# Centred second-layer and output weights, fused residual passes, routing products taken from x, one activation-table set, and exponent bits in the routing iteration

## The chip, the cores and the metric

The kernel runs on one core of a Trainium2 chip. A core has five engines with a queue each: PE (matrix products), DVE (vector), ACT (activation functions, copies), POOL (vector work beside DVE) and SP (here it only issues DMAs). Each queue runs in order, and engines wait for each other through semaphores. The metric is the device time of one execution in microseconds (us), the median of several executions.

## The reference

One transformer layer on x of shape (8, 512, 128), in 32-bit floats:

```
x = x + layernorm(attention(layernorm(x)))          # 16 differential heads, two softmaxes each
x = x + layernorm(ffn(layernorm(x)))

ffn(x):   light = gelu(rms(x, g_l) @ w1_l + b1_l) @ w2_l + b2_l          # 64 hidden, all tokens
          s = x @ routing_token;  b = -relu(s)
          50 times: a = 0.1*log(8) - 0.1*logsumexp((s + b)/0.1);  b = -relu(s + a)
          scores = exp((s + a + b)/0.1);  take the 128 highest of each row's 512
          heavy = gelu(rms(x, g_h) @ w1_h + b1_h) @ w2_h + b2_h          # 512 hidden, chosen tokens
          return light + heavy at the chosen tokens
layernorm(y) = (y - mean(y)) / sqrt(var(y) + 1e-5)                       # over the 128 features
```

Both additions to x take a layernorm of what the block made, so a constant added to all features of a token falls out again.

## The kernel before

The program is four blocks, with a barrier of all engines between them. A tile is 128 tokens by 128 features; a row of the batch has 4 tiles, 8 rows make 32 tiles, and "half 0" and "half 1" are rows 0 to 3 and 4 to 7.

1. Loads, the transposes of the weights (L203 to L259).
2. Projections to q, k and v, split into three bf16 parts and written to scratch in DRAM (L327 to L485). At its end DVE prepares weights (L383 to L394); SP issues the DMAs one after the other.
3. Attention, 8 rows of 8 head pairs (L612 to L965): PE makes scores, ACT takes their exponentials (L877), POOL masks, PE multiplies with v. The last row also starts the norm of the heads: ACT makes the inverse root as Ln and then Exp (`head_roots`, L534), each with its own table load (ACT_TABLE_LOAD).
4. Output projection, both layernorms, routing and the two-layer network (L1046 to L1449). This is where nearly all of the change is.

In block 4 the order on each queue is written out by hand. DVE: statistics of the projected rows `ao` (`attention_stats`), their normalising (`attention_norm`, 16 tiles a half, L1315), POOL adds each row to x (L1060); then statistics of x (`input_stats`), the normalised and rms-scaled `xr` (`input_norm`, again L1315), and one product and sum per tile with the routing token (`routing_scores`, L1356). PE transposes the 32 scores columns (L1275), and DVE and ACT iterate on 8 partitions of 512: 49 steps on DVE (L1394), in groups of 13, 13, 13 and 10, and before each group a rebase, in which ACT takes a logarithm (L1182), DVE makes z (L1388) and ACT takes its exponential f (L1176). Then DVE takes the 128 highest by 16 rounds of MAX and MATCH_REPLACE (L1409, L1410).

Beside the routing PE and ACT run the network: per row five first-layer matmuls (L1266), the gelus (L1149), and the second layers (L1242 light, L1251 heavy); ACT copies them out (`ff_copy`, L1137). `gelus(b)` of one row stands between two rebases on ACT's queue, and PE makes the transposes of the scores after row 1's first layer. POOL adds the heavy bias (L1064). At the end DVE and POOL weight the heavy rows and add the light ones (L1430, L1070, L1073), DVE takes statistics of the sum (L1304), DVE and ACT normalise it (L1315, L1112), POOL and DVE add x (L1078, L1447), and SP stores (L1291).

## Time and profile before

| | |
|---|---|
| median of 3 executions | 885.75 us (882.6 to 885.84) |
| the profiled execution, its own time | 884.21 us |
| its span, first to last instruction | 882.4 us |
| busy: PE, DVE, ACT, POOL | 702.9, 692.6, 543.7, 399.4 us |
| block 1 and 2 | 0 to 103.9 us of the span |
| block 3, attention | 103.9 to 687.0 us |
| block 4 up to the first step of the iteration | 687.0 to 769.35 us |
| iteration and choice of the 128 | 769.35 to 844.66 us |
| the end | 844.66 to 882.4 us |

The 1.8 us between the profiled execution's time and its span lie around the first and the last instruction. A row of a timeline begins with the start and the length of an instruction or of a run of equal ones (xN); in square brackets stands how long the engine was idle before it, and what ended that. SPq is SP issuing DMAs, PEld the load of stationary operands.

### The profile page before, as it was taken

The page shows a single profiled execution, that of the slowest core. Times are in us where ns is not written, and L with a number is a line of the kernel's source. Part 1 is how long each engine was busy: PE and PEld are TensorE (multiplying, and loading weights), DVE is VectorE, ACT ScalarE, POOL GpSimd, SP SyncE. Part 2 cuts the span into 40 slices and gives each one's busy share as a digit, 9 for nine tenths or more (in the row PEclk, how much of TensorE's full clock was granted, in tenths as well). Part 3 has the DMA queues.
Part 4 walks back from the last instruction along what each step waited for, and adds up shares of the span by engine and source line. Part 5 has one row for each costly group of instructions (what it writes and reads, how often), then busy time and mean ns, then how long its engine had stood idle before and what let it go on. Part 6 is the DMA issues. An engine that isn't in the chain of part 4 may idle for free. (4 is left out here: it accounts for less than half of the span.)

```text
span 882.4 us, 24386 instructions
## 1 busy us (share of the span) xinstructions
PE 702.9 (80%) x7456; PEld 415.7 (47%) x7456; DVE 692.6 (78%) x1787; ACT 543.7 (62%) x1009; POOL 399.4 (45%) x975
## 2 busy tenths in 40 slices
PE   1867399999989989998998998999987756498910
PEld 1434265555545544554554554555542752366700
DVE  6674587889878877886986896889861589688997
ACT  1654126777757776775775775777776455477514
POOL 4464224556545554553653554555546322001143
PEclk9998658999989998997997997999989788699955
DMA  4799941221221221221221222122000000000003
GB/s 125 272 405 408 377 99 42 67 62 51 68 69 45 60 54 45 66 67 34 58 66 46 58 58 64 45 67 53 21 2 2 1 1 0 1 1 0 2 0 95
DMA packets 67658, 67.38 MB, mean 76 GB/s; under 512 B 10017, under 2 KB 58210, under 8 KB 67554
## 3 DMA queue, kind: packets, MB, share of 16 engines
q1 hardware_dynamic: 67554, 65.90, 23.8%
q8 instruction: 77, 1.26, 0.6%
q14 instruction: 27, 0.22, 0.1%
HBM read 33.23 MB, written 31.72 MB: 74 GB/s over the span
## 5 line engine op out<-in xcount | busy, mean ns | idle before, releaser
L906 DVE TENSOR_REDUCE nmax<-psum 128x1 f32<-128x512 f32 (+3 forms) x768 | 408.9, 593 | 79.8 <-PE psum L750 78.8
L877 ACT ACTIVATE probs<-psum 128x512 f32<-128x512 f32 x640 | 347.9, 597 | 156.7 <-PE psum L778 155.0
L683 POOL TENSOR_SCALAR_AFFINE_SELECT probs<-probs 128x256 f32<-128x256 f32 (+1 forms) x448 | 188.1, 440 | 220.3 <-ACT probs L877 220.1
L746 PE MATMUL psum<-k_st,q_st 48*128 48x512 bf16 (+3 forms) x1024 | 267.3, 319 | 15.4 <-DVE psum L956 13.8
L778 PE MATMUL psum<-q_st,k_st 51*128 51x512 bf16 (+3 forms) x1024 | 220.0, 311 | 22.4 <-issue 16.6
L748 PE MATMUL psum<-diag_r,diag_l 64*128 64x128 bf16 x1024 | 209.8, 227 | 0.0
L750 PE MATMUL psum<-diag_r,diag_l 64*128 64x64 bf16 x1024 | 187.2, 195 | 0.0
L795 PE MATMUL psum<-probs,v_aug 128*17 128x512 f32 (+3 forms) x2048 | 171.8, 456 | 1.2 <-POOL probs L683 1.2
L750 PEld LDWEIGHTS psum<-diag_r,diag_l 64*128 64x128 bf16 x1024 | 102.8, 101 | 42.8 <-issue 7.6
L778 PEld LDWEIGHTS psum<-q_st,k_st 51*128 51x128 bf16 x1024 | 70.0, 96 | 91.2 <-ACT probs L877 41.8
L748 PEld LDWEIGHTS psum<-diag_r,diag_l 64*128 64x128 bf16 x1024 | 100.4, 98 | 7.7 <-issue 1.1
L746 PEld LDWEIGHTS psum<-k_st,q_st 48*128 48x128 bf16 x1024 | 89.3, 95 | 30.5 <-DVE psum L956 14.2
L795 PEld LDWEIGHTS psum<-probs,v_aug 128*17 128x17 f32 x2048 | 48.6, 99 | 85.7 <-issue 75.8
L811 PE MATMUL psum<-ident,o_t 128*128 128x128 f32 x256 | 42.8, 292 | 21.0 <-ACT nrow L860 19.4
L860 ACT COPY nrow<-psum 12x512 bf16<-12x512 bf16 x64 | 35.7, 558 | 31.7 <-PE psum L764 31.7
L337 POOL TENSOR_TENSOR probs<-res,probs 128x512 bf16<-128x512 f32 x32 | 36.4, 1167 | 37.1 <-ACT probs L436 37.1
L1064 POOL TENSOR_TENSOR heavy<-heavy,b 128x512 f32<-128x512 f32 x8 | 11.3, 1408 | 88.4 <-ACT heavy L1137 88.4
L411 PE MATMUL psum<-xn_t,w_qkv 128*128 128x512 f32 x64 | 35.8, 711 | 15.0 <-ACT xn_t L432 15.0
L1266 PE MATMUL psum<-xr_t,w1g 128*128 128x512 f32 (+1 forms) x80 | 41.2, 645 | 7.8 <-ACT hid L1149 6.2
L1394 DVE SCALAR_TENSOR_TENSOR key<-f,tt 8x512 f32<-8x512 f32 x49 | 37.1, 756 | 6.8 <-ACT f L1176 5.3
L811 PEld LDWEIGHTS psum<-ident,o_t 128*128 128x128 f32 x256 | 28.0, 145 | 30.5 <-issue 22.9
L362 DVE TENSOR_TENSOR res<-psum,probs 128x512 f32<-128x512 f32 x32 | 21.5, 689 | 25.5 <-ACT probs L444 25.5
(159 smaller groups left out, 875.0 us busy)
## 6 DMA issues: line engine op xcount, KB each, us to landing
q_st<-q_scratch SPq DMA_DIRECT2D x128, 96.0 KB, 2.3
k_st<-k_scratch SPq DMA_DIRECT2D x128, 96.0 KB, 2.4
q_scratch<-probs SPq DMA_DIRECT2D x16, 384.0 KB, 4.3
k_scratch<-probs SPq DMA_DIRECT2D x16, 384.0 KB, 4.1
v_scratch<-v_out SPq DMA_DIRECT2D x8, 544.0 KB, 5.5
v_aug<-v_scratch SPq DMA_DIRECT2D x64, 68.0 KB, 1.9
q_scratch<-probs SPq DMA_DIRECT2D x16, 256.0 KB, 4.3
k_scratch<-probs SPq DMA_DIRECT2D x16, 256.0 KB, 4.1
```

Of the source, the lines that this page charges most:

```text
L337: nc.gpsimd.tensor_tensor(parts[:, s, i, slot(i, 2), :], res[:, i, :], parts[:, s, i, 1, :], ALU.subtract).then_inc(s_low, 1)
L683: ins = nc.gpsimd.affine_select(out=v, in_=v, compare_op=ALU.is_ge, fill=0.0, base=0, pattern=[[0, v.shape[1]], [1, P]], channel_multiplie ...
L746: nc.tensor.matmul(bank[:, a * w:(a + 1) * w], q_st[r0:r0 + KR, s, qb * P:w], k_st[r0:r0 + KR, s, 0:w], start=True, stop=False)
L748: nc.tensor.matmul(bank[:, (a + 1) * w - P:(a + 1) * w], diag_l[r0:r0 + 64, 0, :], diag_r[r0:r0 + 64, 0, :], start=False, stop=False)
L750: ins = nc.tensor.matmul(bank[:, (a + 1) * w - 64:(a + 1) * w], diag_l[r0:r0 + 64, 1, :], diag_r[r0:r0 + 64, 1, 64:P], start=False, stop=True)
L778: ins = nc.tensor.matmul(bank[:, col:col + N - kb * P], k_st[r0:r0 + KM, s, kb * P:(kb + 1) * P], q_st[r0:r0 + KM, s, kb * P:N], start=Tru ...
L795: ins = nc.tensor.matmul(psum[32 * c:32 * c + HV, PV_BANK, kb * P:N], v, probs[:, p % 2, g, bank, col:col + N - kb * P], start=(kb == 0), ...
L811: ins = nc.tensor.transpose(psum[:, OT_BANK, t * P:(t + 1) * P], o_t[:, t * P:(t + 1) * P], ident[:, :])
L877: nc.scalar.activation(probs[:, p % 2, g, j % 2], psum[:, exp_bank(p, j), :], ACT.Exp, scale=SCALE).then_inc(s_prob, 1)
L906: nc.vector.tensor_reduce(nmax[:, p % 2, qb, combos[0]:combos[-1] + 1:2], bank[:, 0:len(combos) * w].rearrange("p (a n) -> p a n", n=w), A ...
L1266: nc.tensor.matmul(psum[0:m, BANK_HID[n % 4], :], w1g[:, w0:w0 + m], xr_t[:, b % 2, :], start=True, stop=True).then_inc(s_hid, 1)
L1394: last = nc.vector.scalar_tensor_tensor(out=key[:, 0, :], in0=f[:, :], scalar=K_ROUTE ** k, in1=tt[:, k:k + 1].to_broadcast([B, N]), op0=A ...
```

## The change

The products and the result are the same; where they are made differs.

- **Centred weights.** DVE takes the mean over the output features out of the columns of `w_o`, of the second-layer weights and of both second-layer biases, in block 2. What comes out of these products then has mean zero per token, and its layernorm needs only a scale.
- **Fused residual passes.** `x = ao * scale + x` is one DVE instruction per tile (`attention_added`) for six rows; POOL makes rows 1 and 5 in two. At the end the variance comes from sums of squares (4 rows on ACT, 4 on DVE), and scale and addition of x are one DVE instruction per tile.
- **Routing products from x.** The sums with the routing token are taken of x itself (`routing_dots`) and corrected by mean and scale afterwards; `xr` goes from DVE to ACT (`xr_rows`), row by row between the gelus.
- **Heavy bias by matmul.** The bias is one more row of stationary-times-moving in PE's heavy sum, against the ones that stand under the light hidden layer; POOL's eight additions go.
- **One table set.** ACT loads one set that holds Ln and Exp at its start and again after each run of gelus.
- **Exponent bits.** In the first four rebases DVE takes the exponent of the sum by a shift of its bits and adds it to beta; the mantissa starts the next group. Ln remains before the choice.

```diff
@@ block 2, DVE
-                nc.vector.tensor_scalar(w_o[:, :, :], w_o[:, :, :], o_scale[:, 0:1], None, ALU.mult)
+                link(nc.vector.tensor_scalar(w_o[:, :, :], w_o[:, :, :], o_scale[:, 0:1], None, ALU.mult))
+                link(nc.vector.tensor_reduce(w_o_mean[:, :], w_o[:, :, :], AX.X, ALU.add))
+                link(nc.vector.tensor_scalar(w_o_mean[:, :], w_o_mean[:, :], 1.0 / D, None, ALU.mult))
+                nc.vector.tensor_tensor(w_o[:, :, :], w_o[:, :, :], w_o_mean[:, :, None].to_broadcast([P, 2, P]),
+                                        ALU.subtract)
...
@@ block 4, ACT
-                for b in half(1):
+                out_rows(HALF_ROWS)
+                layer_norm(0, 0)
+                for b in half(1)[1:]:
                     out_rows(b)
                 layer_norm(1, 0)
                 layer_norm(0, 1)
+                xr_rows(0)
+                xr_rows(1)
                 xr_copy(0)
+                layer_norm(1, 1)
                 gelus(0)
+                xr_rows(2)
                 gelus(1)
-                layer_norm(1, 1)
+                nc.scalar.preload_act_table_set(LOG_EXP)
+                xr_rows(3)
 
                 act.wait_ge(s_r, 1)
                 nc.scalar.activation(e[:, :], z[:, :], ACT.Exp, accum_out=zsum[:, :]).then_inc(s_ra, 1)
-                act.wait_ge(s_ra, 1)
-                nc.scalar.activation(ts[:, :], zsum[:, :], ACT.Ln).then_inc(s_ra, 1)
                 done = 2
                 for r in range(REBASES):
-                    act.wait_ge(s_r, 2 + 2 * r)
+                    act.wait_ge(s_r, 2 + r)
                     nc.scalar.activation(f[:, :], z[:, :], ACT.Exp).then_inc(s_ra, 1)
                     for b in range(done, min(done + GELUS_BESIDE[r], B)):
+                        xr_rows(b + 2)
                         gelus(b)
...
@@ block 4, PE: the heavy sum, and the wait of the scores' transposes
                     for t in range(QB):
+                        nc.tensor.matmul(psum[:, BANK_HEAVY, t * P:(t + 1) * P],
+                                         hid[0:LIGHT + 1, b % 2, 0, t * P:(t + 1) * P],
+                                         w2l[:, 1, :], start=True, stop=False)
                         for c in range(HC):
...
-                        pe.wait_ge(s_u, 1)
+                        pe.wait_ge(s_u, 2)
@@ block 4, DVE: the order, and the rebase
                 attention_stats(0)
-                attention_norm(0)
+                attention_added(0)
                 input_stats(0)
                 attention_stats(1)
-                input_norm(0)
-                attention_norm(1)
-                routing_scores(0)
+                routing_dots(0)
+                input_scales(0)
+                attention_added(1)
                 input_stats(1)
-                input_norm(1)
-                routing_scores(1)
+                routing_dots(1)
+                input_scales(1)
...
+                def rebase(total):
+                    link(nc.vector.tensor_scalar(expo[:, :], total.bitcast(I32), 23, None, ALU.logical_shift_right))
+                    link(nc.vector.scalar_tensor_tensor(out=beta[:, :], in0=expo[:, :], scalar=LN2, in1=beta[:, :],
+                                                        op0=ALU.mult, op1=ALU.add))
...
@@ block 4, DVE: the end
+                for h in range(2):
+                    for b in half(h):
+                        routed_sum(b)
+                    for b in half(h)[1::2]:
+                        ins = squares(b)
...
+                    for b in half(h):
+                        for i in range(b * QB, (b + 1) * QB):
+                            ins = nc.vector.scalar_tensor_tensor(out=heavy[:, i, :], in0=heavy[:, i, :],
+                                                                 scalar=vr[:, 0, i:i + 1], in1=x[:, i, :],
+                                                                 op0=ALU.mult, op1=ALU.add)
```

How this stands on the queues. First ACT in block 4, from the roots of half 0 of x and half 1 of `ao` (vl and vr are logarithm and root) to the gelus of row 1; before:

```order
L1096 ACT_TABLE_LOAD
L1096 ACTIVATE vr<-vl 128x16
L1132 COPY xr_t<-psum 128x512
L1149 ACT_TABLE_LOAD
L1149 ACTIVATE hid<-psum,b1c 64x512
L1149 ACTIVATE hid<-psum,b1c 128x512 x4
L1132 COPY xr_t<-psum 128x512
L1149 ACTIVATE hid<-psum,b1c 64x512
L1149 ACTIVATE hid<-psum,b1c 128x512 x4
L1132 COPY xr_t<-psum 128x512
L1088 ACT_TABLE_LOAD
L1088 ACTIVATE vl<-vg 128x16 x2
```

and now, from the same place:

```order
L1102 ACTIVATE vr<-vl 128x16
L1138 ACTIVATE xr<-x,shift,vt 128x128 x8
L1144 COPY xr_t<-psum 128x512
L1094 ACTIVATE vl<-vg 128x16 x2
L1102 ACTIVATE vr<-vl 128x16
L1100 ACTIVATE vr<-vl,shift_col 128x16
L1161 ACT_TABLE_LOAD
L1161 ACTIVATE hid<-psum,b1c 64x512
L1161 ACTIVATE hid<-psum,b1c 128x512 x4
L1144 COPY xr_t<-psum 128x512
L1138 ACTIVATE xr<-x,shift,vt 128x128 x4
```

The roots of half 1 of x (`vl<-vg x2`) stood behind the gelus of rows 0 and 1 and now stand ahead of both, and the xr tiles stand on this queue.

Second, ACT in one group of the iteration, from f of one rebase to f of the next; before:

```order
L1176 ACTIVATE f<-z 8x512
L1137 COPY light<-psum 128x512
L1137 COPY heavy<-psum 128x512
L1149 ACT_TABLE_LOAD
L1149 ACTIVATE hid<-psum,b1c 64x512
L1149 ACTIVATE hid<-psum,b1c 128x512 x4
L1132 COPY xr_t<-psum 128x512
L1182 ACT_TABLE_LOAD
L1182 ACTIVATE ts<-tt 8x1
L1176 ACT_TABLE_LOAD
```

and now:

```order
L1192 ACTIVATE f<-z 8x512
L1138 ACTIVATE xr<-x,shift,vt 128x128 x4
L1149 COPY light<-psum 128x512
L1149 COPY heavy<-psum 128x512
L1161 ACT_TABLE_LOAD
L1161 ACTIVATE hid<-psum,b1c 64x512
L1161 ACTIVATE hid<-psum,b1c 128x512 x4
L1144 COPY xr_t<-psum 128x512
L1197 ACT_TABLE_LOAD
```

One table load and the logarithm are gone, four xr tiles have come in behind f.

Third, DVE at a rebase, from the last group's end to the next group's steps; before:

```order
L1402 SCALAR_TENSOR_TENSOR beta<-ts,beta 8x1
L1388 TENSOR_SCALAR z<-u,beta 8x512
L1390 MEMSET tt 8x1
L1394 SCALAR_TENSOR_TENSOR key,tt<-f,tt 8x512 x13
L1402 SCALAR_TENSOR_TENSOR beta<-ts,beta 8x1
```

and now:

```order
L1429 TENSOR_SCALAR expo<-tt 8x1
L1430 SCALAR_TENSOR_TENSOR beta<-expo,beta 8x1
L1444 TENSOR_SCALAR z<-u,beta 8x512
L1435 TENSOR_SCALAR tt<-tt 8x1
L1449 TENSOR_SCALAR beta<-beta 8x1
L1453 SCALAR_TENSOR_TENSOR key,tt<-f,tt 8x512 x13
```

DVE has one instruction more ahead of z and two behind it, and no longer waits for ACT's logarithm (ts) first.

## Rows read from the trace of the kernel before

**Rows 1.** Span and clock of the core; then the page's chain, by engine.

```profile
core 0: 882.4 us, clock 0.890
DVE 17%; PE 2%; ACT 2%; issue 1%; POOLq 0%; POOL 0%; DVEq 0%; ACTq 0%
```

**Rows 2.** Timeline, end of block 2: start us, length us, engine, line, operation [idle<-releaser].

```profile
103.92 0.48 DVE L956 MEMSET psum<- 128x512 f32 x1 [8.81 <-PEq L319]
```

**Rows 3.** Timeline, last row of attention, ACT's table loads and PE.

```profile
653.33 1.28 ACT L537 ACT_TABLE_LOAD   x1
...
657.63 0.60 PE L778 MATMUL psum<-q_st,k_st 51*128 51x512 bf16 x1 [3.23 <-ACT probs L877]
...
658.16 2.33 PE L795 MATMUL psum<-probs,v_aug 128*17 128x512 f32 x16
...
666.58 1.27 PE L795 MATMUL psum<-probs,v_aug 128*17 128x512 f32 x16
```

**Rows 4.** Timeline, block 4, DVE and ACT ahead of the iteration.

```profile
710.45 0.18 DVE L148 TENSOR_TENSOR vt<-vr 128x16 f32<-128x16 f32 x1 [1.81 <-ACT vr L1096]
...
711.29 7.09 DVE L1315 TENSOR_SCALAR ao<-ao,mv,vr 128x128 f32<-128x128 f32 x16
...
729.10 4.19 DVE L1315 TENSOR_SCALAR xr<-x,mv,vt 128x128 f32<-128x128 f32 x16
...
752.99 0.19 DVE L148 TENSOR_TENSOR vt<-vr 128x32 f32<-128x32 f32 x1 [2.11 <-ACT vr L1094]
```

**Rows 5.** The chain in order of time, first and last of 15 routing sums.

```profile
758.61 0.20 DVE ao L1356
...
761.59 0.20 DVE ao L1356
```

**Rows 6.** Timeline, PE in block 4; then one stretch: busy by engine, PEclk.

```profile
762.35 1.02 PE L1275 MATMUL psum<-ident,u_col 128*8 128x128 f32 x4 [16.95 <-DVE u_col L1374]
...
787.11 3.74 PE L1251 MATMUL psum<-w2h,hid 128*128 128x128 f32 x32
790.78 3.85 PE L1266 MATMUL psum<-xr_t,w1g 128*64 128x512 f32 x8
...
735.00:738.00 3.00, 3.00 (x7) 1.25 (x6) 3.00 (x7) 1.36 (x2) 2.10 (x2) 0.72 0.00 0
```

**Rows 7.** Timeline, DVE in the iteration: steps, and the rebase between two groups.

```profile
769.35 0.68 DVE L1394 SCALAR_TENSOR_TENSOR key<-f,tt 8x512 f32<-8x512 f32 x1 [1.22 <-ACT f L1176]
...
770.79 1.63 DVE L1394 SCALAR_TENSOR_TENSOR key<-f,tt 8x512 f32<-8x512 f32 x1
...
780.11 0.47 DVE L1388 TENSOR_SCALAR z<-u,beta 8x512 f32<-8x512 f32 x1
...
781.93 0.68 DVE L1394 SCALAR_TENSOR_TENSOR key<-f,tt 8x512 f32<-8x512 f32 x1 [1.35 <-ACT f L1176]
```

**Rows 8.** Timeline, ACT in the last group of the iteration.

```profile
806.34 0.63 ACT L1176 ACTIVATE f<-z 8x512 f32<-8x512 f32 x1
...
807.93 1.28 ACT L1149 ACT_TABLE_LOAD   x1
809.23 2.98 ACT L1149 ACTIVATE hid<-psum,b1c 64x512 f32<-64x512 f32 x5
...
815.24 0.20 ACT L1182 ACTIVATE ts<-tt 8x1 f32<-8x1 f32 x1 [1.27 <-DVE key L1394]
```

**Rows 9.** Timeline, from the choice to the end.

```profile
843.80 0.59 PE L1283 MATMUL psum<-ident,sel 8*128 8x8 f32 x4 [3.72 <-DVE sel L1417]
...
844.66 4.97 DVE L1430 SCALAR_TENSOR_TENSOR heavy<-heavy,wcol,light 128x128 f32<-128x128 f32 x4
...
858.22 1.14 DVE L1430 SCALAR_TENSOR_TENSOR heavy<-heavy,wcol,light 128x128 f32<-128x128 f32 x4
...
866.84 3.17 ACT L1112 ACTIVATE heavy<-heavy,nm,vr 128x128 f32<-128x128 f32 x8
...
874.15 3.45 POOL L1078 TENSOR_TENSOR heavy<-heavy,x 128x512 f32<-128x512 f32 x1 [0.68 <-DVE heavy L1315]
```

More of the change, by code:

```diff
@@ L8 @@
 U32 = mybir.dt.uint32
+I32 = mybir.dt.int32
 ALU = mybir.AluOpType
@@ L1105, in layer_norm, with squares @@
                     rsqrt(pairs).then_inc(s_rsq[k], 1)
-                def normed(h):
-                    act.wait_ge(s_nm, h + 1)
-                    for b in half(h)[1::2]:
-                        for i in range(b * QB, (b + 1) * QB):
-                            ins = nc.scalar.activation(heavy[:, i, :], heavy[:, i, :], ACT.Identity,
-                                                       scale=vr[:, 0, i:i + 1], bias=nm[:, i:i + 1])
-                        ins.then_inc(s_on[1], 1)
+                def squares(b):
+                    act.wait_ge(s_y, b + 1)
+                    for i in range(b * QB, (b + 1) * QB):
+                        ins = nc.scalar.activation(light[:, i, :], heavy[:, i, :], ACT.Square, accum_out=ss[:, i:i + 1])
+                    ins.then_inc(s_sqr, 1)
                 def a_copy(b):
@@ L1128, in out_rows, with xr_rows @@
                                    psum[:, BANK_OP, :]).then_inc(s_opc, 1)
+                def xr_rows(b):
+                    act.wait_ge(s_xs, b // HALF_ROWS + 1)
+                    for i in range(b * QB, (b + 1) * QB):
+                        ins = nc.scalar.activation(xr[:, i, :], x[:, i, :], ACT.Identity,
+                                                   scale=vt[:, 0, i:i + 1], bias=shift[:, i:i + 1])
+                    ins.then_inc(s_xr, 1)
                 def xr_copy(b):
@@ L1189, in _ @@
                 ff_copy(B - 1)
+                nc.scalar.preload_act_table_set(LOG_EXP)
                 for h in range(2):
+                    for b in half(h)[::2]:
+                        squares(b)
                     layer_norm(2, h)
-                for h in range(2):
-                    normed(h)
             @block.tensor
@@ L1341, in input_stats, with routing_dots, input_scales @@
                       .then_inc(s_ln[1], 1)
-                def input_norm(h):
+                def routing_dots(h):
+                    for i in range(HT * h, HT * (h + 1)):
+                        ins = nc.vector.tensor_tensor_reduce(out=ao[:, i, :], in0=x[:, i, :], in1=route_row[:, :],
+                                                             scale=1.0, scalar=0.0, op0=ALU.mult, op1=ALU.add,
+                                                             accum_out=dots[:, i:i + 1])
+                    link(ins)
+                    s = tiles(h)
+                    link(nc.vector.scalar_tensor_tensor(out=dots[:, s], in0=mv[:, s, 0], scalar=route_sum[:, 0:1],
+                                                        in1=dots[:, s], op0=ALU.mult, op1=ALU.add))
+                def input_scales(h):
                     dve.wait_ge(s_rsq[1], h + 1)
@@ L1349, in input_norm @@
                                                         in1=vr[:, 1, s], op0=ALU.mult, op1=ALU.mult))
[L1350 to L1359 removed]
+                    nc.vector.scalar_tensor_tensor(out=shift[:, s], in0=mv[:, s, 0], scalar=-1.0, in1=vt[:, 0, s],
+                                                   op0=ALU.mult, op1=ALU.mult).then_inc(s_xs, 1)
@@ L1432, in routed_sum, with squares @@
                                                              in1=light[:, i, :], op0=ALU.mult, op1=ALU.add)
+                    ins.then_inc(s_y, 1)
+                def squares(b):
+                    dve.wait_ge(s_y, b + 1)
+                    for i in range(b * QB, (b + 1) * QB):
+                        ins = nc.vector.tensor_tensor_reduce(out=light[:, i, :], in0=heavy[:, i, :], in1=heavy[:, i, :],
+                                                             scale=1.0, scalar=0.0, op0=ALU.mult, op1=ALU.add,
+                                                             accum_out=ss[:, i:i + 1])
+                    return ins
+                for h in range(2):
+                    for b in half(h):
+                        routed_sum(b)
+                    for b in half(h)[1::2]:
+                        ins = squares(b)
                     link(ins)
-                for h in range(2):
-                    half_stats(heavy, h, routed_sum).then_inc(s_ln[2], 1)
+                    dve.wait_ge(s_sqr, HALF_ROWS // 2 * (h + 1))
+                    nc.vector.tensor_scalar(vg[:, 0, tiles(h)], ss[:, tiles(h)], 1.0 / D, LN_EPS, ALU.mult, ALU.add)\
+                      .then_inc(s_ln[2], 1)
                 for h in range(2):
```

176 lines of the change are left out of this document (92 added, 84 removed).

## Prediction

> **What bounds the kernel now.** I read first the chain of waits that ended last [rows 1]: four fifths of what it names is DVE, and nearly all of that lies behind attention, in a row of short DVE passes with ACT in between. Attention itself is not changed but for two table loads, so I read only where these stand in its last row [rows 3], and whether DVE has room at the end of block 2 [rows 2]. Then come the timelines of block 4 in order of time: the passes ahead of the iteration [rows 4, 5], PE beside them [rows 6], the iteration itself on DVE [rows 7] and on ACT [rows 8], and the end [rows 9]. The reader is to see in each which engine the others wait for, since only that one's time counts. The sum is made against the profiled execution's 884.21 us, whose span is 882.4.
>
> **Block 2.** DVE gets some fifteen instructions more, among them a sum and a subtraction over the 512 columns of the heavy weights, each near the 0.7 us of a 512-column pass on DVE [rows 7]; with the small ones I put them at 4 to 5 us. DVE sits idle for 8.81 us ahead of the barrier, which SP's DMAs hold [rows 2]. That hides them; if the cover went, 5 us would be the price. Two table loads that go in block 1 and two in block 2 are off the path for the same reason. Cost 0.
>
> **Attention.** The head roots load two tables of 1.28 us each; behind them PE waited 3.23 us for ACT's next exponentials [rows 3]. Both loads go: 2.57 us. PE came out of that wait slower: 16 products took 2.33 us, a pair later the same took 1.27 [rows 3], so 1.06 us more go with the wait. I take 3.6 us; between 0 (POOL or PE holds the pair anyway) and 4.7 (the score products of the same stretch were slow as well).
>
> **Block 4 up to the iteration, DVE's part.** Four steps.
> - DVE waited 1.81 us for ACT's first root [rows 4]; the load between Ln and Exp goes (1.28), and the head roots of row 7, two loads on ACT among the copies of the projected rows, no longer push these back. But the root now stands behind row 4's copy. I take 1.7, between 0.5 and 2.8.
> - Normalising 16 tiles took 7.09 us beside POOL's additions; the same instruction on 16 tiles took 4.19 without POOL [rows 4]. So three POOL additions stopped DVE for 2.9. Now DVE has 12 fused tiles of 0.285 (four took 1.14 where POOL was still [rows 9]), 3.4 us, and POOL two instructions, for which I charge 2.0: 5.4, or 1.6 less in each half, 3.2 in all. With POOL working without a break four such tiles took 4.97 [rows 9], so up to 0.5 less per half.
> - `xr` of half 0 leaves DVE: 4.19 [rows 4]. The routing sums stay, 0.213 each (2.98 for 14 steps [rows 5]); five small instructions come in at 0.2. Half 0's sums were also stopped once by POOL. Net 4.0.
> - The load between half 1's Ln and Exp goes, in the 2.11 us that DVE waited there [rows 4]: 1.3.
>
> So DVE has half 1's roots 10.2 us earlier, at 742.8 instead of 752.99 [rows 4].
>
> **Where that gain is lost.** DVE then needs only the routing sums and some small products, and would hand over the scores near 748, 14 us earlier than before. But PE transposes them behind row 1's first layer, and that now waits for ACT, since the same root stands ahead of row 0's gelus. From 742.8: table load 1.28, a gelu 0.7, PE's fifth product of row 0, transposes of row 1, their copy 0.6. A first-layer product takes 0.9 at the full clock (eight halves in 3.85 [rows 6]) and I put it at 1.8 at the lower level, since PE has stood still for some 5 us by then; four transposes took 1.02 after PE had stood still for 16.95 us [rows 6]. That makes 748.2. Row 1's five products follow, the first at the low level, 5.4, and row 2's transposes, 0.5: PE reaches the scores at 754.2, against 762.35 [rows 6]. In the before kernel the clock was granted at 0.72 in the mean of 735 to 738, in the stretch in which it rose from 1.2 to 2.4 GHz [rows 6]. All at the full level would give 751, all at the low one 758.
>
> ACT has row 2's copy behind that (near 754.9), the load of the log set (1.28) and four `xr` tiles of 0.40 (eight took 3.17 [rows 9]): free at 757.8. DVE has z by 754.2 + 0.6 + 1.7 = 756.5. So ACT is last by 1.3. From there e with its accumulated sum 0.7, exponent and beta 0.4, z 0.5 [rows 7], f and its hand-over 0.7: the first step at 760.1 instead of 769.35. **Gain 9.2**, bounds 5.5 to 12.
>
> **The iteration.** A group of 13 steps with its rebase took 769.35 to 781.93, 12.6 us; a step takes 0.72, and one in each group took 1.63 instead of 0.68 [rows 7], beside POOL's bias addition, which goes. The rebase took 2.3, mostly waiting for the two table loads. Now: 13 x 0.722 = 9.4, exponent and beta 0.4, z 0.5, f 0.73: 11.0. The shift of integer bits does not stand in this trace; the small instruction ahead of z took about 0.2, so 0.1 to 0.5 for it. Three full groups save 1.55 each, 4.7.
> In the last group of ten steps ACT comes last: it was done 7.63 us after f (815.24 less 1.27 idle, less 806.34 [rows 8]), and the four `xr` tiles make that 9.2, where DVE needs 8.0. Ln stood 8.9 after f, so 0.3 is lost. **Gain 4.4**, bounds 1 to 6.
> In the full groups ACT's 9.2 lie within 11.0. PE has per row a first layer of 4.4, transposes of 0.5, light 0.9 and the heavy sum, 3.74 for 32 instructions [rows 6], now 40: 4.67. That is 10.5 of 11.0; the room left is small.
>
> **The choice.** From Ln to the first weighted tile passed 29.4 us (815.24 [rows 8] to 844.66 [rows 9]); the rounds of MAX are the same. PE had stood idle for 3.72 before it transposed the selection [rows 9]; the three heavy sums left after Ln take 2.8 more, and PE comes about a us later into this stretch, so PE and DVE end together. I take 0, between 1 gained and 3 lost.
>
> **The end.** From 844.66 to POOL's last addition passed 32.9 us (874.15 + 3.45 [rows 9]). Now, per half: 16 weighted tiles of 0.285, 4.6; eight squares like routing sums, 1.7; scale 0.2; 6.5, twice 13.0. Then per half the root's refinement 0.84 (710.45 to 711.29 [rows 4]) and 16 fused tiles, 4.6; twice 10.8. Together 23.9. ACT squares eight tiles a half beside this; its Identity took 0.40 a tile [rows 9], a whole gelu 0.7, and from the first weighted row it has 5.3 us for eight, so up to 0.65 a tile is hidden, and 0.7 costs 0.4. The last store and what follows, 4.8, stay. **Gain 9.0**, between 7 and 10.
>
> **Sum.** 3.6 + 9.2 + 4.4 + 0 + 9.0 = 26.2; 884.21 - 26.2 = 858.0. The median of the runs is 1.5 above the profiled execution; I say 859.
>
> **A rule weighed.** The load of a table was 1.28 us, and the gelu behind it began 0.02 after its end (807.93 + 1.28, 809.23 [rows 8]). The Trainium skill, page "ScalarE: Activation LUTs", section "What ACT_TABLE_LOAD costs", counts about 1.38 us of draining besides, 2.66 for every switch. The trace shows no such gap, but an engine's drain could lie ahead of the load. By that rule, as a mechanism here: ACT's group has two switches left and would take 9.2 + 2.8 = 12.0, more than DVE's 11.0, so 1.0 is lost in three groups and 2.8 in the last; the two loads gone ahead of the iteration and the two that are left on the way to it cancel, and attention gains 2.8 more: 862.
>
> **The rivals.**
> - *PE decides in the iteration* (18%). It has 0.5 us of room per row, and each row that it makes at the low level costs up to 10 us, of which ACT's room hides about 2. For it: the level falls after a pause, as in attention [rows 3], and it starts the iteration out of one. Against: it no longer waits much within a group, so nothing lets it fall. One row at the low level: 867.
> - *Slower than before* (4%): the same engine at 1.2 GHz for more than two and a half rows. A row at the low level takes 21 against 11 of DVE, so three cost 30, more than the whole gain: 889. Nothing but long pauses on PE would make it, and none is in sight behind 745.
> - *Attention gains nothing* (10%), as POOL's masks or the values' products end the pair anyway: 862. Against it stands PE's 3.23 of waiting for ACT alone.
> - *Switches cost the drain* (3%): 862.
> - *PE keeps the full level from row 0 on, and the copies come earlier* (5%): 853.
> - That loads or passes come back unseen is excluded by the instruction order, in which none stands.
>
> **How the numbers follow.** The forecast has 60%, with 854 to 864 for its own. The range 851 to 869 adds the first rival's single row and leaves out its longer ones, the slow case and some 3% below. Changes under 0.5%, 4.4 us, can't be told from none here: all cases but the slow one lie far beyond that; faster 0.94, the same 0.02, slower 0.04.
>
> **What would show it.** In the changed kernel's profile: no wait of 3 us for ACT in attention's last row; fused tiles at 0.28 and twelve in 5 to 6 us; half 1's root near 739 (742.8 less attention's 3.6); a wait of 5 to 7 us on DVE for the scores' transposes, and one of 1 to 2 us for e; groups of 11.0 us, a last one with DVE waiting about 1 us for ACT's logarithm; PE's transposes of the selection at once with DVE's end; 24 us from the first weighted tile to the last fused one. Wrong it would be if groups came to 12 us or more, if PE ran at the low level behind the first group, or if DVE waited for ACT's squares.

## The result, and the profile after

The changed kernel took 862.29 us in the median of four runs (859.6 to 866.33) against 884.95 for the kernel before (882.6 to 885.84): a ratio of 0.9746, with a 95% interval of 0.9717 to 0.9775. The forecast was 859 us with a range of 851 to 869. The total lies inside; but the sum of its terms was 26.2 us and the two profiled executions differ by 22.5, and one term that I had put at nothing cost 6.

The clock and the chain after, to be held against [rows 1] (the chain's shares are of the span, by engine):

```profile
core 0: 859.9 us, clock 0.898
DVE 10%; PE 7%; ACT 2%; issue 0%; DVEq 0%
```

DVE's share of the chain fell from 17% to 10%, and PE's rose from 2% to 7%: behind attention, DVE now waits for PE in two places (9.10 and 1.62 us in the lines below).

By stages, from the two profiled executions (the start of attention is its first DVE instruction, the start of block 4 the head means of row 7, Ln the last logarithm of the iteration):

| stage | before, us | after, us | change | forecast |
|---|---|---|---|---|
| blocks 1 and 2, to attention's start | 103.9 | 110.1 | +6.2 | 0 |
| attention, to block 4's start | 583.1 | 581.3 | -1.8 | -3.6 |
| block 4 up to the first step | 82.3 | 72.6 | -9.7 | -9.2 |
| iteration, first step to Ln | 45.9 | 41.4 | -4.5 | -4.4 |
| choice, Ln to the first weighted tile | 29.4 | 29.4 | 0 | 0 |
| end | 37.7 | 25.1 | -12.6 | -9.0 |

Timeline of the changed kernel (start us, length us, engine, line, operation, out<-in, count, idle time before and what ended it), the places that the prediction names:

```profile
110.12 0.48 DVE L976 MEMSET psum<- 128x512 f32 x1 [9.22 <-PEq L327]
...
659.99 0.58 ACT L887 COPY o_t<-psum 128x512 f32<-128x512 f32 x1
...
661.88 0.57 ACT L557 ACTIVATE ht<-hv 128x448 f32<-128x448 f32 x1
662.49 0.58 ACT L559 ACTIVATE hy<-ht 128x448 f32<-128x448 f32 x1
...
669.24 0.58 ACT L887 COPY o_t<-psum 128x512 f32<-128x512 f32 x1
...
711.99 5.20 DVE L1358 SCALAR_TENSOR_TENSOR x<-ao,vr,x 128x128 f32<-128x128 f32 x12 [0.17 <-DVE vr L159]
...
749.17 0.18 DVE L1407 TENSOR_TENSOR u_col<-dots,vr 128x16 f32<-128x16 f32 x1
750.32 7.23 PE L1287 MATMUL psum<-xr_t,w1g 128*64 128x512 f32 x10 [0.68 <-ACT xr_t L1144]
757.82 0.60 PE L1296 MATMUL psum<-ident,u_col 128*8 128x128 f32 x4
758.46 0.68 DVE L1422 TENSOR_REDUCE umax<-psum 8x1 f32<-8x512 f32 x1 [9.10 <-PE psum L1296]
762.43 0.14 DVE L1429 TENSOR_SCALAR expo<-zsum 8x1 int32<-8x1 int32 x1 [1.57 <-ACT e L1188]
764.03 0.68 DVE L1453 SCALAR_TENSOR_TENSOR key<-f,tt 8x512 f32<-8x512 f32 x1 [0.53 <-ACT f L1192]
...
774.28 0.63 ACT L1192 ACTIVATE f<-z 8x512 f32<-8x512 f32 x1 [1.81 <-DVE z L1444]
775.01 0.68 DVE L1453 SCALAR_TENSOR_TENSOR key<-f,tt 8x512 f32<-8x512 f32 x1 [0.53 <-ACT f L1192]
...
805.65 0.15 DVE L1462 TENSOR_TENSOR beta<-beta,ts 8x1 f32<-8x1 f32 x1 [1.50 <-ACT ts L1199]
...
834.58 0.19 DVE L1478 COPY wcol<-psum 128x32 f32<-128x32 f32 x1 [1.62 <-PE psum L1304]
834.81 4.29 DVE L1487 SCALAR_TENSOR_TENSOR heavy<-heavy,wcol,light 128x128 f32<-128x128 f32 x16
...
847.85 4.29 DVE L1516 SCALAR_TENSOR_TENSOR heavy<-heavy,vr,x 128x128 f32<-128x128 f32 x16
849.02 8.56 SPq L1312 DMA_DIRECT2D out_dram<-heavy  x8
```

The reader is to see six things. Attention's first instruction stands at 110.12 instead of 103.92 [rows 2]. Between two copies of `o_t` around the head roots passed 9.25 us, with no table load in it. DVE hands over `u_col` (the routing scores, one column per tile) at 749.35, and the transposes of it on PE come only behind ten first-layer products that took 7.23 us; that is the 9.10 us of waiting. A group is 10.98 us (764.03 to 775.01; 12.58 in [rows 7]). In the last group DVE waits 1.50 for ACT's logarithm. And 16 fused tiles take 4.29 us in both places of the end.

### The profile page after: what moved, and what is told of

Same layout as the page of the kernel before. It is cut to its first block and busy times, and to the rows that moved or that the text cites. A ratio compares the mean times of both kernels' runs of the same rounds, so it can differ in the third digit from the quotient of the medians.

```text
span 859.9 us, 24498 instructions
## 1 busy us (share of the span) xinstructions
PE 709.3 (82%) x7520; PEld 418.6 (49%) x7520; DVE 673.1 (78%) x1770; ACT 525.2 (61%) x1030; POOL 367.1 (43%) x951
## 5 line engine op out<-in xcount | busy, mean ns | idle before, releaser
L831 PE MATMUL psum<-ident,o_t 128*128 128x128 f32 x256 | 43.0, 293 | 21.1 <-ACT nrow L880 19.6
L1287 PE MATMUL psum<-xr_t,w1g 128*128 128x512 f32 (+1 forms) x80 | 45.4, 700 | 7.5 <-ACT hid L1161 5.8
L887 ACT COPY o_t<-psum 128x512 f32<-128x512 f32 x64 | 37.1, 580 | 3.4 <-PE psum L815 3.4
L1453 DVE SCALAR_TENSOR_TENSOR key<-f,tt 8x512 f32<-8x512 f32 x49 | 33.3, 679 | 3.6 <-ACT f L1192 2.1
```

Of the source, the lines that this page charges most:

```text
L831: ins = nc.tensor.transpose(psum[:, OT_BANK, t * P:(t + 1) * P], o_t[:, t * P:(t + 1) * P], ident[:, :])
L887: nc.scalar.copy(o_t[:, :], psum[:, PV_BANK, :]).then_inc(s_pvc, 1)
L1287: nc.tensor.matmul(psum[0:m, BANK_HID[n % 4], :], w1g[:, w0:w0 + m], xr_t[:, b % 2, :], start=True, stop=True).then_inc(s_hid, 1)
L1453: last = nc.vector.scalar_tensor_tensor(out=key[:, 0, :], in0=f[:, :], scalar=K_ROUTE ** k, in1=tt[:, k:k + 1].to_broadcast([B, N]), op0=A ...
```

## The experiments

Three questions were open: where the 6.2 us ahead of attention come from, whether the steps of the sum hold one by one, and whether the 9.10 us on DVE are there to be had. Each kernel's profile also gives the stages that its edit does not touch, so one table shows which stages change from one execution to the next. "x at byte" is where the first large tensor stands in each partition of SBUF, as the program's allocation has it, and its remainder by 256; the rates are those of the windows 40 to 60 and 60 to 80 us; "row ends" are the five intervals of over 13 us between two copies of `o_t` (where the loop over attention's rows turns), "last pairs" the four intervals that follow the 60th copy.

| kernel | x at byte (mod 256) | GB/s | attention begins | row ends, sum | last pairs, sum | block 4 to the end |
|---|---|---|---|---|---|---|
| before | 38400 (0) | 406, 407 | 103.9 | 73.5 | 31.7 | 195.4 |
| before_again | 38400 (0) | 407, 406 | 105.3 | 76.1 | 31.8 | 195.4 |
| before_128 | 38528 (128) | 382, 386 | 110.9 | 73.1 | 31.7 | 196.8 |
| after | 38528 (128) | 385, 380 | 110.1 | 76.0 | 27.4 | 168.5 |
| after_again | 38528 (128) | 381, 386 | 110.4 | 73.3 | 30.5 | 168.7 |
| tables_back | 38528 (128) | 382, 387 | 110.0 | 75.7 | 31.7 | 167.1 |
| moved_384 | 38912 (0) | 405, 406 | 104.6 | 74.1 | 27.3 | 167.0 |
| moved_128 | 38656 (0) | 407, 406 | 104.2 | 73.7 | 30.3 | 168.5 |
| six others | 38912 (0) | 402 to 407 | 103.9 to 104.7 | 73.9 to 76.9 | 27.4 to 30.4 | below |

### The two kernels once more

No edit; one profile of each.

> The kernel before, unchanged, profiled once more. In the changed kernel's profile block 2 ends 6.2 us later than in the first profile of before (first DVE instruction of attention at 110.12 instead of 103.92; the DMAs moved some 385 GB/s instead of 405 there), and the five row ends in attention that take over 13 us between two copies of o_t add 2.9 us more. Theory N (these two vary from one execution to the next, whatever the kernel): here attention's first DVE instruction may stand anywhere between 103 and 111, and where the DMA rate in 40:100 us is near 385 GB/s it stands near 110. Theory C (they belong to the changed kernel's layout and code): it stands at 103.9 +- 1 again, with 405 GB/s, and the five row ends sum to 73.5 +- 0.5 us. Span 882 +- 3 by either.

> The changed kernel, unchanged, profiled once more on the same chip as the kernel before. Theory N: attention's first DVE instruction between 103 and 111, not tied to the kernel, and the span follows it. Theory C: 110 +- 1 again, row ends summing to 76.0 +- 0.5 us. From block 4's first DVE instruction to the end 168.5 +- 1 by either.

Measured: 888.2 and 862.84 us, one run each. Attention began at 105.3 and at 110.4, with 407 and 381 GB/s: tied to the kernel, as theory C has it, though 105.3 is 0.4 beyond the bound it was given. The five row ends came to 76.1 in before and 73.3 in after, just the other way round than in the first two profiles: theory N holds for them, and with them the span of before left its 882 +- 3 (886.5). So two of my numbers had to be kept apart: the start of attention belongs to the change, the 2.5 us at the row ends do not.

### Another place in SBUF

```
+        pad = sb("pad", [P, 96])     # moved_384: behind w2l_mean
+        pad = sb("pad", [P, 32])     # moved_128, and before_128 behind b2
```

> The changed kernel with 384 bytes of unused space per partition ahead of the large tensors, so that each of them stands a whole 512 bytes behind its place in the kernel before (128 behind it in the changed kernel). Theory L (part of theory C: the DMAs of block 2 are slower by where their tensors stand in SBUF): attention begins at 103.9 +- 1 again, the rate is 405 GB/s, span 854 +- 3. Theory N, or a cause in the code: no different from the changed kernel on this chip.

> The kernel before with 128 bytes of unused space per partition ahead of x and all that follows it, so that its tensors stand in SBUF where the changed kernel's stand; nothing else differs. Theory L (the place costs the DMAs of block 2): attention's first DVE instruction at 110 +- 1 instead of 103.9 and 105.3, the rate in 40:80 us at 380 to 387 GB/s instead of 406, and the time 5 to 6.5 us longer, ratio 1.006 to 1.007. Rival (the padding of the changed kernel helped by something else, or the two runs differed by chance): 104 to 105, 406 GB/s, ratio 1.000.

> The changed kernel with 128 bytes of unused space instead of the 384: its tensors stand 256 bytes behind their place in the kernel before. Theory L256 (the place matters by whole steps of 256 bytes): attention begins at 104.5 +- 1, 405 GB/s, span 851 to 856. Theory L512 (by steps of 512): something slower than that, 107 to 111.

Measured: moved_384 took 852.8 us and moved_128 856.82, one run each, and before_128 892.69 in the median of six runs, a ratio of 1.0073 (1.0045 to 1.0101) to the kernel before. Windows of before_128, then of moved_384, and the first DVE instruction of attention in each (columns of a window: its length, busy time of PE, PEld, DVE, ACT and POOL with the number of instructions, granted clock, DMA share, GB/s):

```profile
40.00:60.00 20.00, 15.54 (x55) 8.82 (x54) 14.01 (x31) 9.41 (x18) 9.83 (x9) 1.00 1.01 382
110.94 0.48 DVE L957 MEMSET psum<- 128x512 f32 x1 [14.03 <-PEq L320]
...
40.00:60.00 20.00, 15.40 (x49) 8.20 (x48) 13.41 (x31) 10.16 (x20) 9.13 (x8) 0.91 1.04 405
104.60 0.48 DVE L977 MEMSET psum<- 128x512 f32 x1 [5.32 <-PEq L328]
```

The DMA share is about 1 in both: the DMA engines are busy without a break, so block 2 ends when they have moved what there is. From 30 to 95 us they moved 382 GB/s in before_128 and after, and 403 and 404 in before and moved_384; that makes 3.4 us of the 6. The rest lies behind 95 us, where the window 100 to 105 has 272 and 297 GB/s in the first two and 407 and 405 in the others; the cause of that stays open. In the kernel before, 128 unused bytes make the whole loss; in the changed one, 128 or 384 more take it away. It goes by the remainder by 256 bytes, as far as tried: 0, 256 and 512 behind the old place are fast (moved_128 with 407 GB/s), 128 is slow. The change did it unseen: its small new tensors (`w_o_mean`, `route_sum`, the means of the second layers) push x and all behind it by 128 bytes. Which of the moved tensors matters, `probs` with the parts of q and k or `v_out`, was not separated.

The Trainium skill, page "DMA: Bandwidth & Descriptors", section "How a descriptor splits into AXI transactions", says that a transaction starts at a multiple of 256 bytes, so that a descriptor that starts between two of them fetches bytes it does not use. By its figures, as an estimate for the runs of 3, 2 and 1 KB in which q and k leave SBUF here, a shift by 128 bytes makes 204 beats of 192, 6% more. The traces agree in size: 406 against 384 GB/s in the mean of the table's rows, 6%; the transactions themselves no run here shows.

### The tables of blocks 1 to 3 put back

```
             def _(act):
-                nc.scalar.preload_act_table_set(LOG_EXP)
                 input_roots(act, 0)
...
+                nc.scalar.preload_act_table_set(LOG_EXP)
                 a_copy(0)
```

> The changed kernel with the one-set table load at the program's start moved to the start of block 4: blocks 1 to 3 load the tables of Ln and Exp one by one again, the head roots inside attention included. By the prediction's step on attention the pair with the head roots takes 12.2 us again instead of 9.25, and a slower stretch of PE costs 1 us more behind it: 3.6 us, with a range of 3 to 4.4 from the two traces (2.99 + 1.33); ratio to the kernel before 0.978 to 0.979 instead of 0.9746. Rival (attention gains nothing by the loads, since POOL or PE hold that pair anyway): no difference in attention's length but the 1.3 us of the last pair, or none.

Measured: 864.22 us, ratio 0.9779 (0.9751 to 0.9806). That is 0.0033 above the 0.9746 of the change, 2.9 us, but the two intervals overlap, so the profiles have to tell. ACT's timeline of tables_back at the head roots:

```profile
658.97 0.58 ACT L886 COPY o_t<-psum 128x512 f32<-128x512 f32 x1
...
660.98 1.28 ACT L556 ACT_TABLE_LOAD   x1
...
662.87 1.28 ACT L558 ACT_TABLE_LOAD   x1
...
671.21 0.58 ACT L886 COPY o_t<-psum 128x512 f32<-128x512 f32 x1
```

12.24 us from copy to copy, as before, where the changed kernel has 9.25. The last pairs took 31.7 to 31.8 us in all four profiles with the two loads. Without them they are 27.3 to 27.4 in six of ten profiles and 30.3 to 30.5 in four: 4.3 or 1.3 us gained, 3.1 in the mean. The windows of the pair around the roots and of the next one, of after, then of after_again (columns as above), show what differs between the two kinds:

```profile
659.99:669.24 9.25, 8.02 (x71) 2.91 (x68) 5.11 (x13) 7.07 (x16) 5.01 (x14) 0.82 0.00 1
669.24:676.11 6.87, 5.40 (x54) 1.93 (x52) 1.05 (x4) 6.11 (x13) 3.79 (x9) 1.00 0.02 5
...
657.94:668.70 10.76, 9.53 (x71) 3.10 (x68) 5.11 (x13) 7.06 (x15) 5.01 (x14) 0.68 0.00 1
668.70:677.16 8.46, 6.89 (x54) 2.18 (x52) 1.05 (x4) 6.11 (x13) 3.79 (x9) 0.80 0.02 4
```

The granted clock is 0.82 and 1.00 in the one, 0.68 and 0.80 in the other, with the same work in both: PE stood longer at its lower level (1.2 instead of 2.4 GHz). So the step holds, and its size is not one number.

### The scores' transposes ahead, and then the end

scores_early, on the 384 bytes:

```
-                    if b == 1:
+                    if b == 0:
                         pe.wait_ge(s_u, 2)
...
                 xr_copy(0)
+                xr_rows(2)
+                xr_rows(3)
                 layer_norm(1, 1)
                 gelus(0)
-                xr_rows(2)
-                gelus(1)
                 nc.scalar.preload_act_table_set(LOG_EXP)
-                xr_rows(3)
...
-                done = 2
+                done = 1
...
-                        xr_rows(b + 2)
+                        xr_rows(b + 3)
```

> The changed kernel with the 384 bytes, and with PE's transposes of the scores ahead of row 1's first layer instead of behind it, and ACT's e and first f ahead of row 1's gelus; rows 1 to 4 then run beside the iteration and 5 to 7 beside the choice. Tests the prediction's step that DVE's scores are ready long before PE reads them. From the step that hands over u_col: PE transposes at once (0.1 instead of 8.5 us later), e some 0.9 us after z is asked for, the first step of the iteration 4.5 us behind u_col instead of 14.7: 10 us earlier. Theory P (PE then decides at the end of the choice, since its eight rows take what they took): DVE waits 8 to 11 us for the transposes of the selection and the span stays at 851 +- 2. Rival (PE has room): the 10 us show in full, span 841.

Measured: 858.77 us in one run, block 4 to the end 170.2. DVE's timeline:

```profile
746.11 0.68 DVE L1422 TENSOR_REDUCE umax<-psum 8x1 f32<-8x512 f32 x1 [1.18 <-PE psum L1296]
...
750.20 0.68 DVE L1453 SCALAR_TENSOR_TENSOR key<-f,tt 8x512 f32<-8x512 f32 x1 [0.53 <-ACT f L1192]
...
831.86 0.19 DVE L1478 COPY wcol<-psum 128x32 f32<-128x32 f32 x1 [12.45 <-PE psum L1304]
```

The first step comes 5.3 us behind `u_col` instead of 14.7, and all of the 9.4 are waited for again ahead of `wcol`, for PE. That is theory P in kind; but the span is 857.1 instead of its 851 +- 2, 6.0 above moved_384: 3.2 of that lie in attention (582.7 and 579.5 us), which the edit does not touch, and 3.2 in block 4. What DVE waits for at `wcol` are the transposes of the selection, and these stand behind row 7's second layer on PE's queue: whether PE's work as a whole or its order holds DVE, this run alone does not tell.

both_early adds the same for the other end of the queue (here and in the edits below the pad of 384 bytes stays):

```
+                    if b == B - 1:                 # transposes of sel, ahead of second_layer(6)
+                        pe.wait_ge(s_wsel, 1)
...
-                ff_copy(B - 2)
-                ff_copy(B - 1)
...
+                ff_copy(B - 2, (0,))
+                squares(0)
+                squares(2)
+                ff_copy(B - 2, (1,))
...
```

> As scores_early, and PE transposes the selection ahead of row 6's second layer instead of behind row 7's, ACT squares rows 0 and 2 between the last copies, and the last group's xr row is made behind the iteration. If PE's last rows were all that held the end there, DVE's weighted rows begin 11 us earlier, row 7 arrives just ahead of its turn, and the 1.5 us of waiting for the last logarithm go: span 840 +- 2, ratio to the kernel before 0.952 to 0.956. Rival (row 7's heavy sum comes too late and DVE waits for it): 1 us more for each us that it is behind DVE's eleventh weighted row, 843 to 846.

Measured: 847.99 us, ratio 0.9557 (0.9528 to 0.9586); block 4 to the end 164.7. The ratio is at the edge of what the first theory said, but the span, 848.9 in the profile, is not its 840 +- 2, and lies beyond the rival's 843 to 846 too: DVE waited 2.1 us for row 7 and 2.2 for the last logarithm, so the rival's delay was there.

```profile
821.56 0.19 DVE L1485 COPY wcol<-psum 128x32 f32<-128x32 f32 x1 [1.61 <-PE psum L1308]
```

The 12.45 us ahead of `wcol` are 1.61 here. So most of that wait was the order on PE's queue; of PE's work as a whole DVE still feels the 2.1 us at row 7 and an iteration of 42.7 us instead of 41.4.

### PE's rows ahead, and POOL's help

pe_ahead:

```
                 xr_copy(0)
+                gelus(0)
+                nc.scalar.preload_act_table_set(LOG_EXP)
                 layer_norm(1, 1)
...
                     for c in range(L1):
+                        if b == 1 and c == HC:
...                                                # transposes of the scores
+                            second_layer(0)
```

> both_early with row 0's gelus ahead of half 1's root on ACT (which stood idle for 5.1 us ahead of it), and with PE making the scores' transposes and row 0's second layer between row 1's fourth and fifth product. Theory P (after the scores come early, PE's late rows hold the rest: ACT waits for heavy sums in three groups, DVE 2.2 us for the last logarithm and 2.1 for row 7): row 2's first layer starts 7 to 10 us earlier against u_col, groups stand at 10.98 again, the waits for ts and row 7 go: 3 to 6 us less than both_early, median 842 to 845, ratio to before 0.949 to 0.953. Rival (half 1's root now waits for the gelus at PE's low clock, and DVE with it): DVE waits 1 to 3 us for it and the gain is under 2 us.

Measured: 845.72 us, ratio 0.9545 (0.9521 to 0.9569); block 4 to the end 160.6, 4.0 less than both_early in the profiles. Of these 4.0 us, 2.6 lie ahead of DVE's first root (19.6 us behind block 4's start instead of 22.2), where nothing was edited, and 1.3 in the iteration. Of the runs alone no difference between the two can be told, and the median is above the 842 to 845 expected. PE and DVE in pe_ahead:

```profile
755.14 6.49 PE L1302 MATMUL psum<-xr_t,w1g 128*64 128x512 f32 x8 [1.15 <-ACT xr_t L1145]
764.29 2.07 PE L1302 MATMUL psum<-xr_t,w1g 128*128 128x512 f32 x2 [2.66 <-ACT hid L1163]
...
831.10 1.14 DVE L1495 SCALAR_TENSOR_TENSOR heavy<-heavy,wcol,light 128x128 f32<-128x128 f32 x4 [2.08 <-ACT heavy L1151]
```

Row 2's first layer starts 11.0 us behind `u_col` instead of 19.5, the groups are 10.97 again; but its fifth product waits for the gelus of the next group, at PE's lower level, so PE gains little by it, and the 2.08 for row 7 stay. The wait for the last logarithm fell from 2.2 to 1.6 us. Theory P held for the groups, not for row 7, and only in part for the logarithm; the rival's wait of DVE for half 1's root did not come.

no_pool and pe_ahead_no_pool:

```
-        ADDED_BY_POOL = (1, 5)
+        ADDED_BY_POOL = ()
```

> The changed kernel with the 384 bytes, and with DVE adding rows 1 and 5 of the fused residual pass itself instead of POOL. The prediction charged DVE 2.0 us a half for being stopped by POOL's two instructions; 12 fused tiles took 5.20 and 5.14 us, where 12 x 0.285 is 3.42. If those stops are what the help costs, 16 tiles take 4.3 to 4.6 us and each half is 0.6 to 0.9 shorter: u_col 56.2 to 56.8 us behind block 4's first DVE instruction, where the seven rows at hand show 58.0 to 60.6. Rival (the fused form is slow by itself while its tiles come from POOL's and ACT's last writes): 16 tiles take 6.9 us, each half 1.7 longer.

> pe_ahead with no_pool's edit. If POOL's help costs 0.6 to 0.9 us a half and DVE's passes are what the scores wait for, 1.2 to 1.8 us less than pe_ahead; if ACT's root is what they wait for by then, no difference.

Measured: no_pool 852.3 us in one run, block 4 to the end 165.6; pe_ahead_no_pool 846.15, ratio 0.9555 (0.9528 to 0.9581), block 4 to the end 160.5. DVE's fused pass of half 0 in no_pool:

```profile
705.33 4.29 DVE L1359 SCALAR_TENSOR_TENSOR x<-ao,vr,x 128x128 f32<-128x128 f32 x16 [0.17 <-DVE vr L160]
```

Sixteen tiles alone take less than twelve with POOL's help (5.20), and `u_col` comes 56.2 us behind block 4's start, as expected. What of it reaches the time cannot be told. In no_pool DVE then waits 8.1 us for PE, and the first step stands 69.9 us behind block 4's start, where the six profiles with POOL's help and the same order have 71.2 to 72.8; but 852.3 us is one run, as are the 852.8 and 856.82 of moved_384 and moved_128. In pe_ahead_no_pool the 1.8 us that its profile shows from half 0's refinement to the first step cannot be told in the runs either.

pool_beside:

```
+                for b in range(B):
+                    pool.wait_ge(s_ffc, 2 * (b + 1))
+                    row = slice(b * QB, (b + 1) * QB)
+                    nc.gpsimd.tensor_tensor(ao[:, row, :], heavy[:, row, :], light[:, row, :],
+                                            ALU.add).then_inc(s_beside, 1)
...
+                    dve.wait_ge(s_beside, b + 1)
```

> The changed kernel with the 384 bytes, and with eight additions on POOL put back beside the iteration and the choice (each 128x512, into a tile that nothing reads, DVE's weighted rows waiting for them as before). Tests the prediction's step that the one long step in each group of 13 (1.63 instead of 0.68 us) came from POOL's bias addition. By that step: groups of 11.9 to 12.0 us instead of 10.98, four long steps, the iteration 3.8 us longer, and the choice longer by up to 1 us for each addition that falls in it. Rival (the long steps had to do with the table loads or the logarithm that went with the exponent bits): groups of 11.0 as they are.

Measured: 862.43 us in one run, block 4 to the end 172.4, groups of 11.92. POOL and DVE in the first group:

```profile
763.29 1.43 POOL L1092 TENSOR_TENSOR ao<-heavy,light 128x512 f32<-128x512 f32 x1 [28.30 <-ACT heavy L1157]
763.64 1.63 DVE L1461 SCALAR_TENSOR_TENSOR key<-f,tt 8x512 f32<-8x512 f32 x1
765.31 0.68 DVE L1461 SCALAR_TENSOR_TENSOR key<-f,tt 8x512 f32<-8x512 f32 x1
```

The long step is back, with the same 1.63 us as in [rows 7], and it is the one that began under POOL's addition; the rival falls. The iteration was 2.9 us longer, not 3.8: in the last group the 0.95 went into DVE's wait for the logarithm (0.6 instead of 1.5).

The Trainium skill, page "SBUF — State Buffer", section "SBUF: two separate sides", calls the port pair of DVE and POOL an exclusive lock held for a whole instruction. The rows agree nearly: 0.95 us are lost where the step met 1.08 us of POOL's addition still to come.

## Why the prediction was right, and where not

**Block 2, cost 0: wrong, +6.2.** I counted DVE's new instructions and saw that the DMAs hide them. That part held: DVE idles 9.22 us ahead of the barrier, where 5 more were asked of it. But the step took the DMAs' own time as unchanged, though I had named them as what holds the barrier. The layout moved their tensors off the multiples of 256 bytes; before_128 shows the loss in the old kernel, moved_128 and moved_384 take it out of the new one. The runs show that the place matters and what it costs, not the mechanism.

**Attention, 3.6.** The pair at the roots took 3.0 less, where I had put all of the 3.6; PE's wait for ACT there fell from 3.23 to 0.54. The last pair, of which I had said nothing, took 1.3 less, 4.3 in all in this profile, within the bounds of 0 to 4.7. The last pair's windows, before and after (columns as above; the granted clock is the third number from the end), show PE's clock in it:

```profile
676.74:683.02 6.28, 4.35 (x36) 1.65 (x36) 1.11 (x3) 1.57 (x4) 4.57 (x12) 0.73 0.00 0
...
682.41:687.36 4.95, 3.00 (x36) 1.32 (x36) 1.12 (x3) 1.57 (x5) 4.60 (x12) 1.00 0.00 0
```

The stage gained only 1.8 since the row ends cost 2.5 more, which before_again and after_again show to change from one execution to the next. In four of the ten profiles without the loads the gain was 1.3; I had thought of the lower level of PE as a cost of the loads that goes with them, and it comes without them too.

**Block 4 up to the iteration, 9.2: 9.7, by the path foreseen.** Half 1's root was there 53.3 us behind block 4's start (744.67), not the 55.7 that I worked out. Most of these 2.4 us came with DVE's first root: 19.6 us behind that start instead of 23.4, a gain of 3.8 where I had 1.7 and at most 2.8; over the profiles at hand these 19.6 go up to 22.3, so it is 1.1 to 3.8. Little of it reached the first step: DVE then waited for the scores' transposes, 9.10 us instead of the 5 to 7, since PE read them at 757.82. PE's ten products of row 1, in this profile and in after_again, and DVE's wait in after_again:

```profile
750.32:757.55 7.23, 7.23 (x12) 2.67 (x13) 0.00 (x0) 4.23 (x8) 0.00 (x0) 0.64 0.00 0
...
754.03:758.73 4.70, 4.70 (x12) 1.93 (x13) 0.00 (x0) 4.12 (x8) 0.00 (x0) 1.00 0.00 0
759.64 0.68 DVE L1422 TENSOR_REDUCE umax<-psum 8x1 f32<-8x512 f32 x1 [6.57 <-PE psum L1296]
```

Of the six profiles with this order on DVE and PE, after and moved_128 had the first root early (19.6 and 19.7), products of 7.23 and 7.26 us and waits of 9.10 and 9.14; after_again and pool_beside had it at 22.3, products of 4.70 and waits of 6.6, within the forecast; all four reach the first step 72.6 to 72.8 us behind block 4's start, for 73.0 worked out. In between, with the root at 20.7, tables_back and moved_384 have 4.70, 6.6 and 71.2. So the time came near, but not by the one slow product that I had counted at the low level: in two profiles the row cost 2.5 us over 4.70, in four nothing. What sets PE's level there was not tried. ACT's e came 1.57 behind DVE (I had 1.3). scores_early took the wait away and had it back at `wcol`; both_early and pe_ahead show that most of it was the order on PE's queue, since with both ends moved only 2.1 us at row 7 and up to 1.3 in the iteration came back.

**The iteration, 4.4: 4.5.** Groups of 10.98 against 11.0. pool_beside splits it: 0.94 a group is POOL's addition, the remaining 0.66 the rebase without the logarithm and its two loads. DVE's wait for ACT's logarithm in the last group was 1.50 for about 1. PE waited for ACT 0.90 us in the first group and 0.28 in each of the others, and the granted clock was 1.00 in all four groups, so the first rival did not come.

**The choice, 0: the size held, its parts did not.** DVE was done 0.9 us sooner after Ln (27.6 instead of 28.5), by POOL's bias additions once more: beside the last of them `f<-e` took 1.37 us, and now 0.41. PE, which idled 3.72 us ahead of the selection in [rows 9], now comes 1.2 us behind DVE: its row in work at Ln ended 2.1 us later against Ln, where I had about 1, and each of the three heavy sums behind it took about 0.9 more. "At once with DVE's end" was wrong.

**The end, 9.0: 12.6, mis-sized.** From the first weighted tile to the last fused one it was 22.4 us (834.81 to 857.18), not 23.9: tiles of 0.268 instead of 0.285, and ACT's squares 0.30 a tile, so no wait for them. The other 2.1 us lie in the sentence that the last store and what follows it, 4.8, stay: they were 2.7. Stores of the kernel before, in a window from 875 us:

```profile
874.70 4.04 SPq L1291 DMA_DIRECT2D out_dram<-heavy  x7
```

Seven stores of 256 KB went out within 4.04 us, so the last one stood behind others; in the changed kernel each of the eight is issued as its row is done, 8.56 us apart in all. That this spacing is what made the tail shorter was read from the rows and not tried alone.

**The rivals.** Neither a row of the iteration at PE's low level nor the slower case came. That attention gains nothing falls by tables_back, and that PE keeps the full level from row 0 on by row 0's fifth product, which took 2.07 us (746.71) where the groups have 1.13. Switches of tables cost no drain that shows: the groups were 10.98 us, not 12; behind the load at 744.68 (1.28 us) the gelu began at 745.98, 0.02 later, while ahead of it the last Exp had ended 0.01 before. The 1.38 us that the Trainium skill counts there (page "ScalarE: Activation LUTs", section "What ACT_TABLE_LOAD costs") stand on neither side of the load here. So 859 stands near 862.29 in part by luck: 6.2 us in block 2 that I had not seen, and 1.8 that attention fell short, were half paid by 3.6 at the end that I had not seen either.

A better kernel follows from the runs: pe_ahead, 845.72 us, a ratio of 0.9545 against the 0.9746 of the change as it was. About 6 of the 16.6 us between them are the 384 unused bytes.

## What to carry to other kernels

Where DMAs hold a stage, a change's cost is also where it moves the tensors that they read: keep these at multiples of 256 bytes in a partition (128 behind one cost 6 us here), and look at the GB/s of the stage in both profiles before explaining anything else. A wait for a nearly full engine can move down that engine's queue: the scores' transposes moved alone brought the wait back at the selection's, both ends moved, and then PE's rows between them, took block 4 from 167.0 to 168.5 us down to 164.7 and 160.6. So before moving a waiting instruction forward, ask what else stands behind the engine's last row. And beside short DVE passes, work handed to POOL can cost DVE more than it takes off it: 16 tiles alone took 4.29 us, 12 with POOL's help 5.20, though the runs could not tell the difference in the whole.

## What was not expected of the hardware

- The rate of block 2's DMAs went from 406 to 384 GB/s by 128 bytes of place in SBUF, with all engines of the DMA busy in both.
- At the five turns of the loop over attention's rows the interval was 13.6 to 15.8 us where most others are 8.0 to 8.4, and its sum moved between 73.1 and 76.9 us over the fourteen profiles of twelve kernels, with no order by kernel; PE's idle time there has no releaser that the profile shows ("issue", 3.44 us at the first turn of the changed kernel).
- The same ten products of row 1 took 7.23 us at a granted clock of 0.64 in one execution of the changed kernel and 4.70 us at 1.00 in another.
- Exp under the combined table set took as long as under its own: 597 ns in the mean of 640, in both profiles.
